# Row maxima and exponentials over two neighbouring PSUM banks in one instruction, in a differential-attention block on one Trainium2 core

## The edit

The seven banks become one tensor of 128 x 7 x 512, of which `banks[n]` is a view. `_banks()` now gives the two S tiles of a slot, and its two ST tiles, two neighbouring banks each (the neighbouring two of which the later one is free first), before it gives single banks to the other jobs. A row-maximum instruction of VectorE reads both S tiles (128 x 2 x 512) and writes two maxima, and an exponential of ScalarE reads both ST tiles and writes both tiles of probabilities; each waits for both products and lets both banks go when it is done. TensorE's own program text is the same.

```diff
@@ _banks() @@
         for t in range(8 * QUADS):
-            items = [("S", (2 * (t + AHEAD) + j) % TILES, t + 1.0 + 0.4 * j) for j in range(2) if not last or 2 * (t + AHEAD) < TILES]
-            items += [("ST", 2 * t + j, t + 0.9 + 0.4 * j) for j in range(2)]
-            items += [(name, n, PLAN[READ[name]][n] + 0.5) for name, cat in CATEGORY.items() for n in on(name, t, 0)
+            places = range(6 if last and t >= LAST_VALUES[0] - 3 else 7)
+            pairs = [("S", 2 * (t + AHEAD) % TILES, t + 1.2)] * (not last or 2 * (t + AHEAD) < TILES) + [("ST", 2 * t, t + 1.0)]
+            for name, n, end in pairs:
+                x = min(places[:-1], key=lambda x: max(free[x], free[x + 1]))
+                bank[name, n], bank[name, n + 1] = x, x + 1
+                free[x] = free[x + 1] = end
+            items = [(name, n, PLAN[READ[name]][n] + 0.5) for name, cat in CATEGORY.items() for n in on(name, t, 0)
                       if not last or cat != "pre"]
             for name, n, end in items:
-                x = min(range(6 if last and t >= LAST_VALUES[0] - 3 else 7), key=lambda x: free[x])
+                x = min(places, key=lambda x: free[x])
                 bank[name, n] = x
                 free[x] = end
@@ tensors @@
-        banks = [pb(f"bank{n}", [P, T], F32) for n in range(7)]
+        psum = pb("bank", [P, 7, T], F32)
+        banks = [psum[:, n, :] for n in range(7)]
         o_bank = pb("o_bank", [P, T], F32)
@@ ScalarE @@
             def exps(b, q, m):
                 chunk, pair = m // 2, m % 2
-                for j in range(2):
-                    n = 2 * m + j
-                    act.wait_ge(st_ready, 128 * b + 16 * q + n + 1)
-                    act.activation(probs[:, q % 2, chunk, 2 * pair + j, :], job_bank("ST", 16 * q + n, b)[:, :], ACT.Exp,
-                                   scale=exp_unit).then_inc(exp_done, 1)
+                x = bank_number("ST", 16 * q + 2 * m, b)
+                act.wait_ge(st_ready, 128 * b + 16 * q + 2 * m + 2)
+                act.activation(probs[:, q % 2, chunk, 2 * pair:2 * pair + 2, :], psum[:, x:x + 2, :], ACT.Exp,
+                               scale=exp_unit).then_inc(exp_done, 2)
@@ VectorE @@
                 if m == 0:
                     wait(dve, max_split, 8 * b + q - 1)
-                for j in range(2):
-                    dve.wait_ge(s_ready, 128 * b + 16 * q + 2 * m + j + 1)
-                    dve.tensor_reduce(row_max[:, q % 2, m // 2, max_slot(m, j):max_slot(m, j) + 1], job_bank("S", 16 * q + 2 * m + j, b)[:, :], AX.X,
-                                      ALU.max).then_inc(s_used, 1)
+                x, slot = bank_number("S", 16 * q + 2 * m, b), max_slot(m, 0)
+                dve.wait_ge(s_ready, 128 * b + 16 * q + 2 * m + 2)
+                dve.tensor_reduce(row_max[:, q % 2, m // 2, slot:slot + 2], psum[:, x:x + 2, :], AX.X, ALU.max).then_inc(s_used, 2)
```

## The program it belongs to

```python
# x: (8, 512, 256), H = 16, HD = 8
def attention(x, Wq, Wk, Wv, Wo, ...):
    q = rope((x @ Wq.T).reshape(b, t, 2 * H, HD)).reshape(b, t, H, 2, HD)
    k = rope((x @ Wk.T).reshape(b, t, 2 * H, HD)).reshape(b, t, H, 2, HD)
    v = (x @ Wv.T).reshape(b, t, H, 2 * HD)
    q1, q2, k1, k2 = q[:, :, :, 0], q[:, :, :, 1], k[:, :, :, 0], k[:, :, :, 1]
    p1 = softmax(einsum("bthd,bshd->bhts", q1, k1) * HD ** -0.5)
    p2 = softmax(einsum("bthd,bshd->bhts", q2, k2) * HD ** -0.5)
    attn = einsum("bhts,bshd->bthd", p1, v) - lam * einsum("bhts,bshd->bthd", p2, v)
    attn = attn * rsqrt(mean(attn * attn, -1) + EPS) * gamma * (1.0 - LAMBDA_INIT)
    return attn.reshape(b, t, H * 2 * HD) @ Wo.T

def ffn(x, w1, w3, w2):        # w1, w3, w2 rounded to -s, 0, s
    return (silu(x @ w1q.T) * (x @ w3q.T)) @ w2q.T

x = x + attention(layernorm(x))
x = x + ffn(layernorm(x))
```

## The kernel as it stood

| | before |
|---|---|
| median time (3 runs) | 931.66 us (929.03 to 934.72) |
| profiled execution, its own time | 932.22 us |
| span of the profile | 930.4 us |
| busy: PE, VectorE, ScalarE, GpSimd | 838.8, 830.8, 717.1, 639.9 us |
| chain that ended last | PE 52%, VectorE 25%, ScalarE 13%, issue 4%, GpSimd 3% |
| row maxima (L844) | 1024 instructions, 15% of the chain |
| exponentials (L705) | 1024 instructions, 8% of the chain |

### One profiled run, no edit

One profiled execution on the slowest core, in us unless ns is written; L12 is line 12 of the kernel. 1 busy time (PEld: TensorE's weight loads), 2 busy tenths in 40 slices (PEclk: granted clock), 3 DMA queues, 4 the chain that ended last, 5 costly groups with the idle time before them and its releaser, 6 DMA issues.

```text
span 930.4 us, 17767 instructions
## 1 busy us (share of the span) xinstructions
PE 838.8 (90%) x5972; PEld 305.4 (33%) x5972; DVE 830.8 (89%) x1551; ACT 717.1 (77%) x1379; POOL 639.9 (69%) x1230
## 2 busy tenths in 40 slices
PE   5459888999999998999989998999989999999977
PEld 2212322233333332333333332333333432333245
DVE  5897899998999999999999999999999999999254
ACT  2126898878978798789978798789978898878913
POOL 1298785788767886688767886688767886446622
PEclk8656999999999999999999999999999999999998
DMA  6400022011120122002220122002220121000010
GB/s 207 158 24 2 36 92 73 10 36 56 49 70 2 59 92 66 17 12 88 64 70 2 58 92 65 18 9 91 64 69 2 59 92 41 20 24 2 2 46 23
DMA packets 43500, 47.89 MB, mean 51 GB/s; under 512 B 5990, under 2 KB 35986, under 8 KB 43410
## 3 DMA queue, kind: packets, MB, share of 16 engines
q1 hardware_dynamic: 43410, 46.76, 15.8%
HBM read 29.45 MB, written 17.30 MB: 50 GB/s over the span
## 4 chain that ended last, share of the span: by engine, by line
PE 52%; DVE 25%; ACT 13%; issue 4%; POOL 3%; DMA 1%; SPq 1%; DVEq 0%; POOLq 0%; ACTq 0%
DVE row_max L844 15%; PE o_bank L550 13%; PE bank L536 9%; ACT probs L705 8%; PE bank L608 8%; PE bank L568 5%; PE bank L526 4%; PE bank L556 4%; PE bank L617 4%; PE bank L575 3%; DVE stats L863 2%; DVE x1n L910 2%; ACT x_res L769 2%; PE bank L595 1%; DVE o_scaled L858 1%
## 5 line engine op out<-in xcount | busy, mean ns | idle before, releaser
L844 DVE TENSOR_REDUCE row_max<-bank 128x1 f32<-128x512 f32 x1024 | 642.4, 680 | 44.6 <-PE bank L536 43.2
L705 ACT ACTIVATE probs<-bank 128x512 f32<-128x512 f32 x1024 | 560.0, 603 | 88.8 <-PE bank L526 78.3
L526 PE MATMUL bank<-q_stack,k_stack 32*128 32x512 f16 x1024 | 253.1, 392 | 27.3 <-DVE row_max L844 13.4
L550 PE MATMUL o_bank<-probs,v_sb 128*17 128x512 f32 x2016 | 269.0, 606 | 0.0
L536 PE MATMUL bank<-k_stack,q_stack 32*128 32x512 f16 x1024 | 215.5, 400 | 26.8 <-DVE row_max L844 22.6
L536 PEld LDWEIGHTS bank<-k_stack,q_stack 32*128 32x128 f16 x1024 | 51.2, 91 | 280.4 <-ACT probs L705 122.5
L1210 POOL TENSOR_TENSOR o_rms<-o_ms,minus_half 128x8 f32<-128x8 f32 x62 | 103.2, 1664 | 4.9
L608 PE MATMUL bank<-x2T,t 128*114 128x512 f16 x384 | 101.9, 393 | 3.7 <-DVE x2T L896 1.1
L526 PEld LDWEIGHTS bank<-q_stack,k_stack 32*128 32x128 f16 x1024 | 63.5, 91 | 87.3 <-DVE row_max L844 39.2
L1225 POOL TENSOR_TENSOR gT<-x1n,gT 114x512 f16<-114x512 f32 x48 | 55.6, 1159 | 30.9 <-ACT gT L774 30.9
L1193 POOL TENSOR_TENSOR o_diff<-o_scaled 128x128 f32<-128x128 f32 x62 | 28.4, 459 | 45.4 <-DVE o_scaled L858 45.3
(11 more groups left out here) (154 smaller groups left out, 994.3 us busy)
## 6 DMA issues: line engine op xcount, KB each, us to landing
q_stack<-stack_q SPq DMA_DIRECT2D x64, 128.0 KB, 2.2
k_stack<-stack_k SPq DMA_DIRECT2D x64, 128.0 KB, 2.3
x_pre<-in_x SPq DMA_DIRECT2D x8, 512.0 KB, 3.9
stack_q<-parts SPq DMA_DIRECT2D x8, 512.0 KB, 2.8
stack_k<-parts SPq DMA_DIRECT2D x8, 512.0 KB, 3.2
x_res<-in_x SPq DMA_DIRECT2D x8, 512.0 KB, 3.9
out<-x SPq DMA_DIRECT2D x7, 512.0 KB, 3.0
stack_q<-parts SPq DMA_DIRECT2D x8, 256.0 KB, 3.4
```

The costliest lines, as they stand in the source:

```text
L526: pe.matmul(bank[:, :], k_stack[rows, q, chunk * P:chunk * P + P], q_stack[rows, q, :], start=True, stop=True).then_inc(st_ready, 1)
L550: mm = pe.matmul(sums[32 * slot:32 * slot + VD + 1, :], v_sb[:, b % 2, c, head, :], probs[:, q % 2, c, slot, :], start=(c == 0), stop=(c = ...
L705: act.activation(probs[:, q % 2, chunk, 2 * pair + j, :], job_bank("ST", 16 * q + n, b)[:, :], ACT.Exp, scale=exp_unit).then_inc(exp_done, 1)
L844: dve.tensor_reduce(row_max[:, q % 2, m // 2, max_slot(m, j):max_slot(m, j) + 1], job_bank("S", 16 * q + 2 * m + j, b)[:, :], AX.X, ALU.ma ...
```

## On the chip

New time over old: 1.0837, so slower.

| | before | after |
|---|---|---|
| median time | 931.18 us (4 runs) | 1009.25 us (4 runs, 1009.09 to 1009.54) |
| span of the profile | 930.4 us | 1007.3 us |
| busy: PE, VectorE, ScalarE | 838.8, 830.8, 717.1 us | 873.8, 814.3, 688.8 us |

The changed kernel is slower: ratio 1.0837, 95% interval 1.0803 to 1.0871, or 78 us.

What follows compares the result with a forecast made beforehand. The prediction saw a loop of three nearly full engines (PE, VectorE, ScalarE) tied by seven banks. About 30 us come off VectorE and more than half returns as waits: 931.7 - 30 + 17 = about 918 us, range 893 to 948.

Steps and rivals of the forecast that it cites:

- the term for waits: Between TensorE and its consumers: banks handed over in pairs shrink slack, returning 17 us of the 30 us gain as waits.
- The cheaper instructions: Fused instructions occupy less: VectorE's row maxima gain 20 to 40 us (30 used), ScalarE's exponentials some 20 us at most.
- TensorE's overlap: On TensorE, both score products of a pair run side by side more often: some 60 us busy time, part only waiting.
- The way to the other side: Pairs waiting for the later of two unrelated banks hold PE back 0.05 us or more in 512 slots: 950 us; slower 0.29.

## Review

### Why the prediction was wrong

It forecast a faster kernel, 918 us, and at most 948 us. The kernel takes 1009.25 us against 931.18.

**Main cause.** Banks handed over in pairs, above all given back in pairs. With the kernel before changed only so that the two single instructions of a pair wait for both products and let both banks go behind the second, it took 1030.18 us against 930.22: 100 us lost with no fused instruction and with the old assignment of banks. With the same wait for both products but each bank let go by itself, it took 936.36 us. So late start costs 7 us, and late release 94 us on top. Some 20 of these 94 us come with a lower granted clock, 0.930 on average against 0.959 (an estimate: the traces then have 144 against 77 us at the lower of TensorE's two levels, and in one trace 7 us of that made a sequence 2 us longer). In the changed kernel the mean clock is 0.952, against 0.955 before, and at full clock throughout one of the eight sequences takes 112.6 us against 104.7 us: the clock doesn't explain its 78 us.

Taken apart on the new tables of banks: the tables with single instructions cost 36 us (966.53 us), the paired handover on them 57 us more (1023.34 us), and the shorter fused instructions return 14 us (1009.25 us). 36 + 57 - 14 = 79 us, against 78 measured. The split depends on the order: with the paired handover on the old tables first (1030.18 us), the new tables cost nothing on top (1023.34 us). That fits two changes that take away the same overlap.

**The step that failed: the size of the term for waits.** The prediction named the coarser handover and the shrinking slack between the engines, but put the waits that they bring at 17 us, "more than half" of a gain of 30 us, with no row behind it. They are 57 + 36 = 93 us. The trace of before had what was needed to see that they could be large. ScalarE occupies 0.55 us for one exponential (560.0 us / 1024), and the transposed score products that feed it (ST, two in each of the 64 slots of a sequence) start one by one as single exponentials end. In that trace four exponentials ran back to back over 2.20 us, and the products for the last two of them started at 428.33 and 428.81 us. Fused, TensorE gets both banks only when the 1.03 us are over (at 428.90 us in the trace after), makes both products from 428.96, and ScalarE starts again at 429.51: 0.61 us idle. Over the whole run ScalarE's wait for ST products rises from 78.3 to 209.6 us. The assignment of the banks says the same: 103 of 128 ST products took a bank that the *first* instruction of a pair in the slot before had let go, and a fused instruction lets it go one instruction later.

**The cheaper instructions: near in size for VectorE, too small for ScalarE, off in worth.** A row maximum over 1024 elements was put at about 1210 ns; it takes 1220. Its group's busy time fell by 21.6 us, inside the estimated 20 to 40 us but under the 30 us that the sum used. The exponentials were to gain 20 us at most and gained 35.5 us. Of these 57 us 14 us reach the end: with two single instructions in place of each fused one, under the same paired handover, the kernel took 1023.34 us against 1009.25 us. Fusing only the row maxima, on the engine that was 94% busy in the middle of the run, cost 18 us on top of the new tables (984.04 against 966.53 us), and fusing only the exponentials 26 us (992.99 us).

The Trainium skill, page Perfetto Trace Analysis, section Optimizing Scalar/DVE Operations, says that grouping into larger operations can improve throughput if the engine is saturated, and that breaking instructions up may let work be completed sooner where Scalar and Vector aren't saturated but cause bubbles on other engines. By busy share in the middle of the run, 94% and 85%, VectorE above all looked like the first case. Yet fusing its row maxima cost 18 us and fusing ScalarE's exponentials 26 us, and the other engines waited longer, as in the second case. The measurement decides: here the busy share didn't tell the two cases apart. The section puts the data-access overhead of one instruction on PSUM at about 125 ns for VectorE and 51 ns for ScalarE; here fusing a pair saved 21.6 / 512 = 42 ns and 35.5 / 512 = 69 ns of busy time.

**TensorE's overlap: wrong.** Some 60 us of busy time were to come off because both products of a pair would start together more often. This read the S and the ST products (the ones for the row maxima and for the exponentials) one line at a time, 0.21 and 0.25 us each, with 0.20 us as full overlap. But products of the two lines overlap each other too: counted together the 2048 score products of before occupied 296.1 us, 0.14 us each. After the change, each line by itself sums to 14 us less (468.6 to 454.3 us), but together they occupy 327.0 us, 31 us more, and TensorE's busy time as a whole rose from 838.8 to 873.8 us. Overlap was lost and not gained. The wait of the weight loads that the prediction took as waiting for banks, 280.4 us, was so in part: 122.5 us of it ended with an exponential and 58.7 us with a row maximum.

**The way to the other side: right direction, wrong mechanism.** The prediction's slower case was pairs waiting for the later of two unrelated neighbouring banks, 950 us (its own 0.05 us in each of 512 slots is 26 us, which gives 957 us). With single instructions, tables with the same assumed times of release but free choice of banks lose as much (964.27 us) as those with neighbouring ones (966.53 us), so neighbourhood isn't the cost. And merely waiting for both products of a pair cost 7 us on the old tables (936.36 us). What the two new tables have in common is that they hold both banks of a pair to be free at one moment, where those of before put the second later: banks let go by second instructions of the slot before go to 50 (neighbouring) and 55 (free choice) of the 128 ST products of a sequence, 13 before. That this is the mechanism of the 36 us was argued from the tables and not isolated.

The page Perfetto Trace Analysis of the Trainium skill, section Optimizing Tensor Performance (Matmuls), wants independent products to rotate through different banks so that their evacuation overlaps the next products. Both kernels rotate through the same seven banks, and in the traces the overlap is there where each bank is given back by itself: ScalarE waits 78.3 us for ST products before, and 209.6 us in the changed kernel, which gives them back in pairs.

### What to carry to other kernels

Where one engine fills buffers that another empties and few are spare, the moment of release matters more than the cost of the instruction: before fusing, look in the order of the buffers for who takes the half that the first instruction lets go. A cheap test is to keep the single instructions, wait for both inputs and signal both behind the second; here that alone showed 100 us. Start late if need be (7 us here), but give back early. A schedule of buffers that gives back one at a time should also know the moment at which each comes free: with single instructions, tables that put both banks of a pair at one moment took 964 to 967 us against 930 us (that this is the reason was argued, not isolated). And a line's busy time in the profile doesn't show what it overlaps with other lines: count the lines together before forecasting more overlap.

### What the runs showed of the hardware

One exponential over 128 x 1024 in two PSUM banks takes 1025 ns, against 1.09 us that two of 128 x 512 occupy together, and one maximum over 128 x 1024 takes 1220 ns, against 1.25 us: two instructions of 512 elements a partition already overlap so well that fusing saves 3% (row maxima) and 6% (exponentials) of their busy time. In the place shown from the trace after, once the banks were released, ScalarE stood idle for 0.61 us until its next exponential could start, 0.39 us of them the product itself.
